# Splitting the MLP's weights in smaller pieces on GpSimd, and a gated output that stays in PSUM

## The edit

Each weight matrix of the MLP is split in 8 pieces of 256 columns, a cast and a subtraction each, and the semaphore is raised after the last. For units 0 to 5 VectorE writes the gated output back to the PSUM bank that it read, and ScalarE's copy (the high part) and VectorE's subtraction (the low part) read it there. The last two units keep it in SBUF, from where TensorE reads it.

```diff
+PIECES = 8
+PIECE = KT * INNER // PIECES
...
-            nc.vector.scalar_tensor_tensor(out=g.OG, in0=g.bank[5][:], scalar=g.onorm[:, 0:1], in1=g.gT[:, o, :],
-                                           op0=ALU.mult, op1=ALU.mult).then_inc(S("OG"), 1)
+            nc.vector.scalar_tensor_tensor(out=g.bank[5][:] if o < SPLIT_UNITS else g.OG, in0=g.bank[5][:],
+                                           scalar=g.onorm[:, 0:1], in1=g.gT[:, o, :], op0=ALU.mult, op1=ALU.mult
+                                           ).then_inc(S("OG"), 1)
...
-            nc.vector.tensor_tensor(g.og_parts[1][:, o, :], g.OG, g.og_parts[0][:, o, :].bitcast(F32), ALU.subtract
+            nc.vector.tensor_tensor(g.og_parts[1][:, o, :], g.bank[5][:], g.og_parts[0][:, o, :].bitcast(F32), ALU.subtract
...
-            nc.scalar.activation(g.og_parts[0][:, o, :], g.OG, ACT.Copy).then_inc(S("split_high"), 1)
+            nc.scalar.activation(g.og_parts[0][:, o, :], g.bank[5][:], ACT.Copy).then_inc(S("split_high"), 1)
...
+    def piece(x, i):
+        rows = "p k n -> p (k n)" if len(x.shape) == 3 else "p n -> p n"
+        return x.rearrange(rows)[:, i * PIECE:(i + 1) * PIECE]
...
-        nc.gpsimd.tensor_copy(parts[0], w).then_inc(*g.p.next())
-        g.p.wait(pool)
-        nc.gpsimd.tensor_tensor(parts[1], w, parts[0].bitcast(F32), ALU.subtract).then_inc(S("mlp_split"), 1)
+        for i in range(PIECES):
+            nc.gpsimd.tensor_copy(piece(parts[0], i), piece(w, i)).then_inc(*g.p.next())
+            g.p.wait(pool)
+            last = nc.gpsimd.tensor_tensor(piece(parts[1], i), piece(w, i), piece(parts[0], i).bitcast(F32),
+                                           ALU.subtract)
+        last.then_inc(S("mlp_split"), 1)
```

## The program it belongs to

```python
x = x + 0.5 * ffn(layernorm(x))                 # 8 experts, the best 2 of each row
# inside the attention block, on layernorm(x):
o = scan(step, S0, (q, k, v, g, beta))          # recurrence over 256 rows, 16 heads
gate = h @ wga @ wgb
o = rmsnorm(o, o_norm_w) * silu(gate)           # the gated output
x = x + o.reshape(B, T, H * DV) @ wo
h2 = rmsnorm(x, ln2_w)
x = x + (silu(h2 @ w_gate) * (h2 @ w_up)) @ w_down
...
x = x + 0.5 * ffn(layernorm(x))
```

## The kernel as it stood

| | |
|---|---|
| time, median of 3 runs | 272.67 us (270.8 to 273.08) |
| span of the profiled execution, slowest core (3) | 271.7 us |
| spans of the 8 cores in it | 256.0 to 271.7 us |
| mean granted TensorE clock: core 3, core 1 (the fastest) | 0.922, 0.990 |
| busy: PE, DVE, ACT, POOL | 89%, 69%, 54%, 51% |

### Profiler output for the unedited kernel

The page is one execution under the profiler, slowest core; times in us unless marked ns, Lnnn a source line. Parts: engine busy times, 40 slices in busy tenths (PEclk is TensorE's granted clock), DMA queues, the critical chain, the costliest instruction groups (busy, mean ns, idle before and its releaser), DMA issues.

```text
span 271.7 us, 5526 instructions; the slowest of 8 cores (256.0 to 271.7 us)
## 1 busy us (share of the span) xinstructions
PE 241.9 (89%) x1855; PEld 213.9 (79%) x1855; DVE 186.6 (69%) x483; ACT 146.0 (54%) x497; POOL 139.3 (51%) x279
## 2 busy tenths in 40 slices
PE   7867989998999889979799999997998696999992
PEld 7757878477988788868688888886797584999992
DVE  3695835719999899996733686789638946335574
ACT  2361024689889788985732467755537145333240
POOL 2093943810115888787387348898004502992150
PEclk9995999999999999997855899999669889999999
DMA  5949900301446430151339221131010106300001
GB/s 132 250 106 241 279 24 0 117 1 27 120 100 153 144 82 10 22 105 21 99 57 359 71 60 25 36 74 46 4 26 15 39 0 192 120 0 2 0 2 41
DMA packets 35372, 21.75 MB, mean 80 GB/s; under 512 B 16720, under 2 KB 34320, under 8 KB 35344
## 3 DMA queue, kind: packets, MB, share of 16 engines
q1 hardware_dynamic: 35344, 21.40, 29.6%
HBM read 20.07 MB, written 1.31 MB: 79 GB/s over the span
## 4 chain that ended last, share of the span: by engine, by line
PE 39%; ACT 7%; DVE 7%; issue 2%; DVEq 0%; ACTq 0%
PE bank L102 11%; PE bank L1355 4%; PE bank L659 3%; DVE u_eo L1207 3%; PE bank L1380 3%; PE bank L782 2%; PE bank L774 2%; PE bank L1365 2%; PE bank L1327 2%; PE bank L735 2%; ACT F L798 1%; ACT Y L807 1%; DVE x L435 1%; PE bank L1321 1%; PE bank L763 1%
## 5 line engine op out<-in xcount | busy, mean ns | idle before, releaser
L854 DVE SCALAR_TENSOR_TENSOR conv<-bank,conv_taps,conv 128x254 f32<-128x254 f32 (+2 forms) x128 | 54.9, 474 | 9.4 <-ACT conv L931 7.3
L1022 PE MATMUL bank<-hT,projections_or_mlp 128*128 128x256 f32 x192 | 45.4, 380 | 0.0
L1022 PEld LDWEIGHTS bank<-hT,projections_or_mlp 128*128 128x128 f32 x192 | 35.3, 190 | 4.4 <-issue 0.2
L1126 POOL TENSOR_TENSOR Yb<-Yb,outer 128x60 f32<-128x60 f32 (+24 forms) x104 | 32.1, 308 | 8.1
L1123 POOL TENSOR_TENSOR outer<-Lb,Yb 128x60 f32<-128x60 f32 (+24 forms) x82 | 23.5, 286 | 17.3 <-DVE Yb L1126 7.2
L659 PE MATMUL bank<-ident 128*128 128x128 f32 x166 | 25.4, 310 | 3.1 <-POOL ident L1651 2.0
L659 PEld LDWEIGHTS bank<-ident 128*128 128x128 f32 x166 | 23.2, 220 | 3.9 <-POOL ident L1651 2.0
L931 ACT ACTIVATE conv<-bank,conv_taps 128x256 f32<-128x256 f32 x48 | 20.5, 491 | 9.9 <-PE bank L1022 9.9
L545 POOL TENSOR_TENSOR hidden_lo<-hc,hidden_hi 128x512 fp32r<-128x512 f32 x8 | 10.3, 1288 | 18.7 <-ACT hidden_hi L481 18.6
L1686 POOL TENSOR_TENSOR conv<-conv,hc 128x512 f32<-128x512 f32 x6 | 7.6, 1271 | 21.4 <-DVE conv L854 21.4
L435 DVE SCALAR_TENSOR_TENSOR x<-bank,comb,x 128x256 f32<-128x256 f32 x32 | 13.3, 475 | 5.2 <-PE bank L102 5.1
(11 more groups left out here) (255 smaller groups left out, 715.7 us busy)
## 6 DMA issues: line engine op xcount, KB each, us to landing
experts_or_gates<-in_Wa_dram SPq DMA_DIRECT2D x16, 128.0 KB, 3.7
experts_or_gates<-in_Wb_dram SPq DMA_DIRECT2D x8, 256.0 KB, 4.8
projections_or_mlp<-in_wq_dram SPq DMA_DIRECT2D x8, 256.0 KB, 3.5
projections_or_mlp<-in_wk_dram SPq DMA_DIRECT2D x8, 256.0 KB, 4.2
projections_or_mlp<-in_wv_dram SPq DMA_DIRECT2D x8, 256.0 KB, 5.0
wo<-in_wo_dram SPq DMA_DIRECT2D x8, 256.0 KB, 3.0
Lb<-l_dram SPq DMA_DIRECT2D x12, 128.0 KB, 2.8
wgb<-in_wgb_dram SPq DMA_DIRECT2D x8, 128.0 KB, 4.3
```

Source lines behind the costliest of these rows:

```text
L854: last = nc.vector.scalar_tensor_tensor(out=out, in0=g.bank[c][:, at:at + T - s], scalar=g.taps[:, c * TAPS + TAPS - 1 - s, u * PER + hh:u ...
L1022: last = nc.tensor.matmul(g.bank[c][:, hh * T:(hh + 1) * T], g.wqkv[:, u % WSLOTS, c, k, hh * DH:(hh + 1) * DH], g.hT[:, k, :], start=(k = ...
L1126: ops.tensor_tensor(Y[:, 0:width, j + 1:], Y[:, 0:width, j + 1:], terms, ALU.subtract).then_inc(*own.next())
```

## On the chip

| | before | after |
|---|---|---|
| time, median of 5 runs | 272.67 us (270.8 to 273.16) | 264.22 us (261.59 to 272.41) |
| span of the profiled execution, slowest core | 271.7 us (core 3) | 260.1 us (core 7) |
| median of the 8 cores' spans in it | 265.7 us | 255.7 us |
| from the third u_eo to the last one, slowest core | 48.18 us | 38.58 us |
| granted clock of TensorE in that stretch | 0.86 | 1.00 |

The time of the profiled execution after is 261.98 us.

A forecast was written before the change was run, and what follows sets the result against it. In the last third, the recurrence's ring of waits through TensorE was taken to bound the kernel, with VectorE's held u_eo taking over. 271.7 us less 5.0, 1.5 and 3 gave about 262.5 us, between 258 and 267.

The forecast's parts named there:

- That a two-operand read from SBUF is what is held: Last third of the kernel: VectorE's u_eo, 0.15 us alone, is held for a whole GpSimd operation, taking 3.79 and 4.18 us.
- That a piece bounds the hold: VectorE's operations beside GpSimd's weight splits: a hold lasts at most one piece, about 0.7 us (subtraction) or 0.5 us (cast).
- a wait of 0.7 us hides behind TensorE's projection: Between u_eo and O: O could not start until about 2 us after u_eo anyway, so 0.7 us hides there.
- The sum: Rounds with the two holds: 271.7 us less 5.0, 1.5 and 3, about 262.5 us.
- That the low part of the gated output is no longer held: VectorE's subtraction for the gated output: reading PSUM, it should no longer be held at all.
- GpSimd's price: GpSimd's weight splits: about 10 us each instead of 6.9; gate and up end near 196, first MLP product starts at 231.
- The feared way to end slower: Back stage: u_eo and wo_lo held each round, TensorE idles a little and runs more at low clock, 277 us; slower 0.03.
- What stays: Core 3, around 130 us: the lost clock there stays after the change.

## Afterwards

### Why the prediction was right

The main cause of the measured outcome: GpSimd's operations of 2048 columns held one VectorE operation with two SBUF operands for about 4 us, twice, and TensorE, which waits two steps behind it for the recurrence's output, stood idle 2.15 and 1.95 us on the slowest core and then ran on at half clock (0.50 granted from 192 to 202 us and from 216 to 219). Cut into pieces, the holds are at most some tenths of a microsecond and a round takes 9.16 us again. The stretch from the third of the 4-column operations to the last, five rounds, fell from 48.18 to 38.58 us on the slowest core of each profile, 9.6 of the 11.6 us between the two spans. With the pieces alone the ratio was 0.971 and the stretch 38.72 us; with the PSUM part alone the median was 275.19 beside 275.05 us before, and the shortest execution 269.94 beside 269.87 us. Of the other 2.0 us between the spans 1.7 lie ahead of the stretch (its start is at 176.31 us before and 174.59 after), where the change does nothing: there the clock was low on the slowest core of either profile, 0.71 before and 0.76 after from 120 to 155 us. This part is luck.

- **That a two-operand read from SBUF is what is held**: right. With that 4-column operation reading one operand from PSUM (a stand-in value, so that the norm is not the reference's) and the splits left whole, it took 0.15 us in the middle of a GpSimd operation of 4.89 us, and the hold passed to the next operation with two SBUF operands. The Trainium skill, SBUF — State Buffer, section Who interferes with whom, says that a VectorE instruction with two SBUF inputs contends with a GpSimd instruction that reads SBUF. The same page of the Trainium skill, section Summary: rules for kernel authors, says that the second of them to issue is blocked until the first finishes. The traces agree with both (3.79 and 4.18 us that end with GpSimd's subtraction).
- **That a piece bounds the hold and that a wait of 0.7 us hides behind TensorE's projection** (its products with `wo`): right. On the slowest core the 4-column operation took up to 0.35 us and the low part of `wo` behind it up to 0.88 us, and TensorE's turn of the output in that round showed no wait; the longest 4-column operation of any core, 0.74 us, also left its round at 9.16 us.
- **The sum** (5.0 us for the first hold with its clock, 1.5 us for the half clock in the round after it, about 3 us for the second hold): right term by term. These stretches took 14.13, 10.65 and 14.24 us before and 9.16, 9.16 and 11.12 us after, so that 5.0, 1.5 and 3.1 us came back. Taken off the span of 271.7 us the three terms leave 262.2 us, written as about 262.5; the span after was 260.1 us, by the luck told above, the time of the same execution 261.98 us and the median 264.22 us. For the first hold the prediction did not say how much was the wait and how much the clock. All waits together cost 4.6 us (43.16 us against 38.58, on a core that had both holds and kept its clock), and the clock 5.0 us on the slowest core. With TensorE given 8 products of no use in each wait and the holds left in place, the clock stayed at 1.00 and the stretch took 43.1 to 43.2 us on seven cores, and the ratio was 0.979: by the size of the two ratios about half of the gain is the clock (their intervals, 0.965 to 0.993 and 0.951 to 0.969, leave this share wide), and it falls when TensorE has nothing to do in the wait, though not every time.
- **That the low part of the gated output is no longer held**: right in the trace (0.68 us in every round, against 0.84 and 1.37 us in the two rounds of the holds before), but worth only 0.14 us in the stretch.
- **GpSimd's price**, about 10 us for each weight instead of 6.9: measured 9.3 to 9.7 us. The up part ended at 192 us and the down part at 209 on the core whose first MLP product starts at 219.7, so nothing waited for them. The feared way to end slower, small holds in every round that leave TensorE idle, did not come: there are more holds, but each is hidden, and the stretch is 38.56 to 38.62 us on all eight cores.
- **What stays**: low clock around 130 us, as the prediction said, though not on core 3, which it named. The granted clock from 120 to 155 us was 0.76 on the two slowest cores after (260.1 and 258.3 us) and 0.90 to 0.95 on the six others (252.4 to 256.1 us); before it was 0.71 on core 3, the slowest, and 0.95 to 1.00 on the others. Which core ends last is thus settled ahead of the place of the change in both kernels. Why the clock falls there wasn't tried.

### What to carry to other kernels

When a short VectorE operation takes microseconds in one round and a tenth of one in another, look for the GpSimd operation that ends when it ends: if its operands are both in SBUF, cut GpSimd's operation into pieces shorter than the slack behind it, even if GpSimd's total grows (here 6.9 to 9.6 us). Moving one operand to PSUM frees that operation alone; the next with two SBUF operands is caught in its place. Price a wait of TensorE with the half clock that may follow it, which here doubled the cost on the slowest core.

### What the runs showed of the hardware

- Two GpSimd operations with no wait between them still let a held VectorE operation in: wo_lo, held by a subtraction until 184.88 us, ran before the cast listed from 184.82 us, which came out at 0.86 us instead of 0.40. So it goes both ways: a GpSimd piece that finds a VectorE operation at work is stretched too (another from 0.73 to 1.06 us).
- In the kernel before, TensorE's first wait, 2.12 to 2.16 us on all eight cores, was followed by 1.2 GHz instead of 2.4 on seven of them, for 10 to 14 us; the eighth kept its clock. The second wait, 1.93 to 1.97 us, was followed by it on six, for 3 to 7 us. The waits of 0.34 us that are left after the change were followed by it on no core.
